# Cross-attention scores as three rounded products, denominators in quarters, and a new last stage in a decoder layer

## The edit

The keys and queries of the cross-attention are stored as a rounded part (`hi`) and the rest (`lo`), both in the format float32r, and a score is the sum of three products, hi·hi, hi·lo and lo·hi, each for four heads in turn. Scores run two steps ahead of the values, and a step's twelve matmuls signal once. There are eight buffers for exponentials. VectorE adds 2048 columns in one instruction, takes the reciprocal of the denominators and multiplies. A matmul with ones over 512 columns becomes four over 128 columns, one in each of four steps. The last block is a function of its own without the sums' way through DRAM, with two sets of input buffers, four of output, and the bias `bout` added by a matmul. `exact_attention` follows the new layouts.

```diff
+                    sp.wait_ge(s_klo, GROUPS * n + GROUPS)
                     for g in range(GROUPS):
-                        sp.wait_ge(s_k, GROUPS * n + g + 1)
-                        sp.dma_start(k2_dram[GROUPS * b + g, :, bass.ds(jc * HALF, HALF)], k_sb[:, g, :]).then_inc(s_kst, 16)
+                        for i, part in enumerate((k_hi, k_lo)):
+                            sp.dma_start(k2_dram[GROUPS * b + g, i].rearrange("h q t -> (h q) t")
+                                         [:, bass.ds(jc * HALF, HALF)], words(part[:, g, :])).then_inc(s_kst, 16)
...
+                    dve.wait_ge(s_kst, 128 * n + 128)
+                    for g in range(GROUPS):
+                        dve.wait_ge(s_khi, GROUPS * n + g + 1)
+                        dve.tensor_tensor(k_lo[:, g, :], ps[g][:], k_hi[:, g, :].bitcast(F32),
+                                          ALU.subtract).then_inc(s_klo, 1)
...
-                            pe.wait_ge(s_k, GROUPS * n + GROUPS)
+                            pe.wait_ge(s_klo, GROUPS * n + GROUPS)
...
-        k_sb = [sb(f"d_k{i}", [P, L]) for i in range(2)]
-        q_sb = [sb(f"d_q{i}", [P, N]) for i in range(2)]
+        k_hi, k_lo = ([sb(f"d_k{c}{i}", [P, L], F32R) for i in range(2)] for c in ("hi", "lo"))
+        q_hi, q_lo = ([sb(f"d_q{c}{i}", [P, N], F32R) for i in range(2)] for c in ("hi", "lo"))
         v_sb = [sb(f"d_v{i}", [P, JT, P]) for i in range(2)]
-        NP = 4
+        NP = 8
...
-        on_pe = [7, 13]
+        PAIR_STEPS = 2 * 2 * STEPS
+        on_pe = [6, 11]
+        QUARTER = HALF // 4
...
             def load(it, par):
-                sp.dma_start(k_sb[par][:], k2_dram[it]).then_inc(s_k[par], 16)
-                sp.dma_start(q_sb[par][:], q2_dram[it]).then_inc(s_q[par], 16)
+                for c, (k, q) in enumerate(((k_hi, q_hi), (k_lo, q_lo))):
+                    sp.dma_start(words(k[par][:]), k2_dram[it, c].rearrange("h q t -> (h q) t")).then_inc(s_kq[par], 16)
+                    sp.dma_start(words(q[par][:]), q2_dram[it, c].rearrange("h q t -> (h q) t")).then_inc(s_kq[par], 16)
                 sp.dma_start(v_sb[par][:], v2_dram[it]).then_inc(s_v[par], 16)
...
+            def scores(i, par, s, nth=None, first=False):
                 f, j = divmod(s, JT)
                 if s == 0:
-                    pe.wait_ge(s_k[par], 16 * nth)
-                    pe.wait_ge(s_q[par], 16 * nth)
-                for pair in range(2):
-                    q = 2 * s + pair
-                    if q >= NS:
-                        pe.wait_ge(s_pr, exps_done(it, q - NS))
-                    elif not first:
-                        pe.wait_ge(s_pr, exps_done(it - 1, max(r for r in range(2 * STEPS) if r % NS == q)))
-                    for h in range(2):
-                        own = slice((2 * pair + h) * DK, (2 * pair + h + 1) * DK)
-                        last = pe.matmul(sc_ps[q % NS][:, h * HALF:(h + 1) * HALF], k_sb[par][own, j * P:(j + 1) * P],
-                                         q_sb[par][own, f * HALF:(f + 1) * HALF], start=True, stop=True)
-                    last.then_inc(s_sc, 1)
...
+            def ones_quarter(source, k, start, stop):
+                cols = slice(k * QUARTER, (k + 1) * QUARTER)
                 for h in range(4):
-                    last = pe.matmul(den_ps[32 * h:32 * h + 32, :], ones[:], acc[f][:, h * HALF:(h + 1) * HALF],
-                                     start=False, stop=True, skip_group_check=True)
-                last.then_inc(s_den, 1)
-            def body(i, last):
+                    last = pe.matmul(den_ps[32 * h:32 * h + 32, cols], ones[:],
+                                     source[:, h * HALF + k * QUARTER:h * HALF + (k + 1) * QUARTER],
+                                     start=start, stop=stop, skip_group_check=True)
+                return last
+            def probs_quarter(it, f, at):
+                for first in on_pe:
+                    k = at - first
+                    if 0 <= k < 4:
+                        if at == on_pe[0]:
+                            pe.wait_ge(s_dsb, NH * it + f + 2)
+                        last = ones_quarter(probs[(JT * f + first) % NP], k, at == on_pe[0], False)
+                        if k == 3:
+                            last.then_inc(s_pd, 1)
+            def sums_quarter(it, f, k):
+                if k == 0:
+                    pe.wait_ge(s_acc, added(it, f, on_dve[-1]))
+                last = ones_quarter(acc[f], k, False, k == 3)
+                if k == 3:
+                    last.then_inc(s_den, 1)
...
+                    for s in range(STEPS):
+                        if s + 2 < STEPS:
+                            scores(i, par, s + 2)
+                        elif not (last and par == 1):
+                            scores(i + par, 1 - par, s + 2 - STEPS, nth=i + 1 + par)
+                        values(i, par, s, i + 1)
+                        f, at = divmod(s, JT)
+                        probs_quarter(it, f, at)
+                        if at < 4 and f == 1:
+                            sums_quarter(it, 0, at)
+                        if at < 4 and f == 0 and not (first and par == 0):
+                            sums_quarter(it - 1, 1, at)
...
+                act.wait_ge(s_sc, STEPS * it + s + 1)
+                act.wait_ge(s_pv, STEPS * it + s + 1)
+                if bj in on_pe:
+                    act.wait_ge(s_pd, NH * len(on_pe) * (before + 1) + len(on_pe) * bf + on_pe.index(bj) + 1)
+                else:
+                    act.wait_ge(s_acc, added(before, bf, bj))
...
+                dve.wait_ge(s_pr, exps_done(i, group(par, s, 1)))
+                if j == 1:
+                    dve.wait_ge(s_dsb, NH * it + f + 1)
+                    dve.tensor_tensor(acc[f][:], probs[(s - 1) % NP][:], probs[s % NP][:], ALU.add).then_inc(s_acc, 1)
+                else:
+                    dve.wait_ge(s_acc, added(it, f, on_dve[on_dve.index(j) - 1]))
+                    dve.tensor_tensor(acc[f][:], acc[f][:], probs[s % NP][:], ALU.add).then_inc(s_acc, 1)
...
-                dve.tensor_copy(den_sb[f][:], den_ps[:]).then_inc(s_dsb, 1)
-            with dve.Fori(0, ITS) as it:
-                for j in on_dve:
-                    add(it, 0, j)
-                collect(it, 0)
-                add(it, 1, on_dve[0])
-                collect_sums(it, 0)
-                for j in on_dve[1:]:
-                    add(it, 1, j)
-                collect(it, 1)
-                collect_sums(it, 1)
+                dve.reciprocal(den_sb[f][:], den_ps[:]).then_inc(s_dsb, 1)
+                dve.wait_ge(s_osb, NH * it + f + 3)
+                dve.wait_ge(s_dsb, NH * it + f + 3)
+                dve.tensor_tensor(o_sb[f][:], o_sb[f][:], den_sb[f][:], ALU.mult).then_inc(s_quot, 1)
...
+            def low_queries(n, g):
+                if g == 0 and n >= 1:
+                    dve.wait_ge(s_qst, 16 * 2 * GROUPS * n)
+                dve.wait_ge(s_qhi, GROUPS * n + g + 1)
+                dve.tensor_tensor(q_lo[:, g, :], z_ps[g % 2][:], q_hi[:, g, :].bitcast(F32),
+                                  ALU.subtract).then_inc(s_qlo, 1)
...
+def feed_forward(nc, sem, attn_dram, w, res_dram, ident, ones, ffn_tiles, s_small, out):
...
+            load(0)
+            load(1)
+            for n in range(CHUNKS):
+                if n + 2 < CHUNKS:
+                    load(n + 2)
+                if n >= 1:
+                    store(n - 1)
+            store(CHUNKS - 1)
...
+            for n in range(CHUNKS):
+                residual(n, 0)
+                if n + 1 < CHUNKS:
+                    low(n + 1, 0)
+                residual(n, 1)
+                if n >= 2:
+                    for t in range(TC):
+                        result(n - 2, t)
+                if n + 1 < CHUNKS:
+                    low(n + 1, 1)
+                if n >= 1:
+                    low_transposed(n - 1)
+                residual(n, 2)
+                if n >= 1:
+                    for j in range(4):
+                        gather(n - 1, j)
+                residual(n, 3)
+                variance(n)
+                if n >= 1:
+                    for j in range(4, HH):
+                        gather(n - 1, j)
+                normalise(n)
+            for t in range(TC):
+                result(CHUNKS - 2, t)
+            low_transposed(CHUNKS - 1)
+            for j in range(HH):
+                gather(CHUNKS - 1, j)
+            for t in range(TC):
+                result(CHUNKS - 1, t)
...
+            def outputs(n):
+                if n == 0:
+                    pe.wait_ge(s_pick, 3)
+                pe.wait_ge(s_g, HH * (n + 1))
+                for t in range(TC):
+                    pe.matmul(x_ps[t][:], pick[:], bout_parts[:], start=True, stop=False)
+                    pe.matmul(x_ps[t][:], g_sb[:, n % 2, t * P:(t + 1) * P], wo2[:], start=False, stop=True).then_inc(s_f, 1)
+            for n in range(CHUNKS):
+                project(n, 0)
```

(186 more changed lines are left out.)

666 lines of the change are left out of this document (330 added, 336 removed).

## The computation

```python
x = x + attention(layernorm(x))                 # 16 heads of 64, q and k normalised
q = layernorm(x) @ w_q.T; k = ctx @ w_k.T; v = ctx @ w_v.T     # 16 heads of 32
a = softmax(where(mask == 0, -1e9, (q / 32 ** 0.5) @ k.T))
x = x + (a @ v) @ w_o.T
s = layernorm(x) @ Win + bin_                   # 64 units
g = (relu(s[..., None] * W1 + b1) * W2).sum(-1) + b2           # 16 hidden values per unit
x = x + g @ Wout + bout
```

## Baseline

| | |
|---|---|
| median of three runs | 2074.2 us (2070.83 to 2078.05) |
| the profiled execution | 2076.75 us, span 2075.0 us |
| TensorE busy | 1842.4 us (89%) |
| VectorE busy | 1263.2 us (61%) |
| ScalarE busy | 1097.1 us (53%) |
| GpSimd busy | 205.3 us (10%) |
| mean granted TensorE clock | 0.953 |

### Profiler output for the unedited kernel

How to read it: one execution, slowest core, us unless ns; L and a number is a source line. 1 busy time by engine, 2 the same in 40 slices (tenths; PEclk the granted TensorE clock), 3 DMA queues, 4 the chain that set the end, 5 groups by cost and what they waited for, 6 DMA issues and landing times. The chain is left out here.

```text
span 2075.0 us, 31315 instructions
## 1 busy us (share of the span) xinstructions
PE 1842.4 (89%) x10816; PEld 1013.9 (49%) x10816; DVE 1263.2 (61%) x1484; ACT 1097.1 (53%) x1379; POOL 205.3 (10%) x115
## 2 busy tenths in 40 slices
PE   5799999999999999599937887999999999996754
PEld 4666666666666664377736673222222222221632
DVE  6355555555555556344426644887877878875685
ACT  2355555555555556343311224877877878874222
POOL 1111111111111110000005310000000000000421
PEclk9899999999999999799969998999999999998977
DMA  3000000000000000566799713011011011001621
GB/s 112 1 26 11 27 10 25 10 25 20 25 16 20 25 11 12 194 218 222 244 232 205 180 66 138 7 62 57 6 62 57 6 62 57 6 11 43 174 65 56
DMA packets 91827, 145.59 MB, mean 70 GB/s; under 512 B 9040, under 2 KB 55120, under 8 KB 89680
## 3 DMA queue, kind: packets, MB, share of 16 engines
q1 hardware_dynamic: 91728, 144.23, 22.9%
HBM read 101.74 MB, written 42.47 MB: 70 GB/s over the span
## 5 line engine op out<-in xcount | busy, mean ns | idle before, releaser
L1408 ACT ACTIVATE d_p<-d_sc 128x1024 f32<-128x1024 f32 x512 | 496.4, 1022 | 138.5 <-PE d_sc L1342 126.6
L1434 DVE TENSOR_TENSOR d_acc<-d_acc,d_p 128x1024 f32<-128x1024 f32 x384 | 443.3, 1220 | 86.8 <-ACT d_p L1408 86.7
L1342 PE MATMUL d_sc<-d_q,d_k 32*128 32x512 f32 x2048 | 332.7, 647 | 21.7 <-ACT d_p L1408 8.4
L543 ACT ACTIVATE probs<-sc_ps 128x1024 f32<-128x1024 f32 x256 | 248.3, 1022 | 93.7 <-PE sc_ps L445 80.4
L1354 PE MATMUL d_ops<-d_p,d_v 128*32 128x512 f32 x2048 | 274.2, 608 | 1.2 <-ACT d_p L1408 1.2
L645 DVE TENSOR_TENSOR pacc<-pacc,probs 128x1024 f32<-128x1024 f32 x192 | 226.4, 1221 | 41.6 <-ACT probs L543 41.6
L456 PE MATMUL o_ps<-probs,qkv 128*64 128x512 f32 x1024 | 247.7, 605 | 0.0
L1342 PEld LDWEIGHTS d_sc<-d_q,d_k 32*128 32x128 f32 x2048 | 113.5, 184 | 242.9 <-ACT d_p L1408 125.7
L609 DVE TENSOR_REDUCE ss<-sq 128x8 f32<-128x512 f32 x64 | 43.9, 686 | 252.3 <-ACT qkv L527 252.3
L418 PE MATMUL m_ps<-w_hi,xnT_hi 128*128 128x384 f32 x512 | 181.3, 354 | 12.9 <-DVE klo L630 8.4
L420 PE MATMUL m_ps<-w_hi,xnT_lo 128*128 128x384 f32 x512 | 174.7, 341 | 0.0
(11 more groups left out here) (175 smaller groups left out, 2354.3 us busy)
## 6 DMA issues: line engine op xcount, KB each, us to landing
c_mask<-mask SPq DMA_DIRECT2D x34, 512.0 KB, 5.3
c_raw<-ctxT SPq DMA_DIRECT2D x10, 1024.0 KB, 7.6
attnT_dram<-o_sb SPq DMA_DIRECT2D x16, 512.0 KB, 2.7
k_dram<-c_k SPq DMA_DIRECT2D x32, 256.0 KB, 7.4
v_dram<-c_v SPq DMA_DIRECT2D x32, 256.0 KB, 4.7
boraw<-attnT_dram SPq DMA_DIRECT2D x8, 1024.0 KB, 18.7
brbc<-rsum_dram SPq DMA_DIRECT2D x16, 512.0 KB, 18.3
d_k<-k_dram SPq DMA_DIRECT2D x8, 1024.0 KB, 5.0
```

Of the source, the lines that this page charges most:

```text
L543: act.activation(probs[j % 2][f][:], sc_ps[f][:], ACT.Exp, scale=DH ** -0.5).then_inc(s_pr, 1)
L1342: last = pe.matmul(sc_ps[q % NS][:, h * HALF:(h + 1) * HALF], k_sb[par][own, j * P:(j + 1) * P], q_sb[par][own, f * HALF:(f + 1) * HALF], ...
L1408: act.activation(probs[s % NP][:, pair * 2 * HALF:(pair + 1) * 2 * HALF], sc_ps[q % NS][:], ACT.Exp, scale=DK ** -0.5).then_inc(s_pr, 1)
L1434: dve.tensor_tensor(acc[f][:, cols], acc[f][:, cols], probs[s % NP][:, cols], ALU.add).then_inc(s_acc, 1)
```

## Expected

The prediction took TensorE to bound the cross-attention before and VectorE after the change; 2074 - 50 (cross-attention) - 35 (last block) + 14 (keys and queries) gave about 2003 us, range 1965 to 2040.

## On the chip

Change in run time: -2.8%.

The changed kernel takes 2018.3 us (median of four runs, 2011.68 to 2022.68) where the kernel before, run four times beside it, takes 2076.12 us: a ratio of 0.972, 95% interval 0.9688 to 0.9752, 58 us less. The profiled execution took 2011.68 us with a span of 2009.8 us; it is the fastest of the four, so the traces differ by 65.2 us where the medians differ by 57.8.

The account below looks back on a forecast made before the run.

Parts of the forecast that it names:

- Four heads side by side: Cross-attention scores: if four heads overlap as well as two, three rounded products take 0.7 us, about 0.8 with the start.
- The way in which the kernel would have become slower: Cross-attention scores: rounded products of four heads do not overlap, 61 us a half, kernel near 2350 us; slower given 0.05.
- VectorE as the new limit: Cross-attention: VectorE becomes the longest at 36 us a half, against TensorE's 34 and ScalarE's about 31.
- waits that tie the three engines: Cross-attention half: waits between TensorE, VectorE and ScalarE lift VectorE's 36 us to some 37.
- The cross-attention, a gain of about 50 us: Sixteen halves fall from about 640 us to 592, a gain of about 50 us.
- The last block, 35 us less: Last block, about 175 us long: without the sums' way through DRAM and with more buffers, 35 us less.
- 14 us against it: Twice the bytes of keys and queries: some 6 us before the first score, 8 us in the blocks making them.

## Looking back

### Why the prediction was right, and where its numbers were off

The kernel became 57.8 us faster (2076.1 to 2018.3 us), and the main cause is two gains of about the same size, each shown by a run. The new last block alone, put into the kernel before with the softmax division left out, made it 36.6 us faster (2039.1 us). In the changed kernel, float32 scores in place of the three rounded products cost 34.5 us (2052.8 against 2018.3). Against these stand 13.8 us by which the first exponential of the cross-attention comes later, read from the two traces. 36.6 + 34.5 - 13.8 is 57.3 us, and 57.8 were measured; the match is closer than the method deserves, since the split of the matmuls with ones into quarters (9.7 us when undone) and the reciprocals that now stand in the cross-attention (16 us when replaced by copies) are also in it with opposite signs, and costs that lie beside other limits do not simply add.

In what follows a half is the 16 steps over 512 queries of one group of heads; the cross-attention has sixteen.

Point by point, with 2003 us predicted and 2018.3 measured:

- **Four heads side by side: right.** The prediction took the 0.23 us between rounded products of two heads as the price for four. The changed kernel's products of four heads stand 0.23 us apart, and scores and start take 0.90 us from the first product to the values, where about 0.8 were forecast. For a half TensorE was forecast at 34 us and is busy 34.0 (544.71 / 16). The way in which the kernel would have become slower, products of heads one after the other, did not occur; the 2350 us given for it do not follow from its own terms, which add up to about 2390 (16 halves of 61 us in place of 37, on 2003). The page "FP8 and Floating Point Precision" of the Trainium skill says in its section "TensorE Precision Notes" that a true float32 matmul makes four passes through the array; three products against four passes give an estimate, by the page's figure, of 0.75. The traces agree in direction: from the first score to the values, three rounded products take 0.90 us and one float32 product 1.08 us, a ratio of 0.83, and the measured ratio decides.
- **VectorE as the new limit: half of the truth.** The prediction summed VectorE to 36 us a half, 37 with waits. That sum was good: the reciprocal, forecast at twice 1.753 us, took 3.36, the adds come every 2.32 us for the 2.4 forecast, and VectorE's own 34.9 us with 1.0 of waits for the denominators and 0.2 for exponentials are the 36.19 us measured. But when a copy took the place of the reciprocal, 2.7 us less VectorE work a half gave only 0.94 us (2002.3 us), since a second limit stands there that the prediction had hidden in "waits that tie the three engines": the loop in which the next scores wait for an exponential to free their buffer and the next exponential waits for the scores, 2.18 us a step, 34.9 us a half. ScalarE was counted at its busy 31 us, and the 0.24 us in each step in which it waits for scores were not. One product in place of three, with the reciprocal kept, gave nothing (2024.0 us); both reliefs at once took the kernel to 1969.0 us. That the forecast length held although it left this loop out was luck: the loop happens to be as long as VectorE's own work, and a longer one would have set the half by itself.
- **The cross-attention, a gain of about 50 us: mis-sized.** 592 us were forecast and 588.1 measured, so the new length was right in size. The old one was not: it was put at 640 us, 40 a half, from a window that held other work as well, and is 627.6, 38.97 a half. The gain in the traces is 39.5 us. This term is the one that was mis-sized, by 10 us.
- **The last block, 35 us less: right in size.** The prediction gave two reasons, no more way through DRAM for the sums and more buffers, but no sum for the 35 us. The traces give 39.4 us, the run with this part alone 36.6. Of the 39.4 us, 9.6 lie ahead of the first matmul of the projection (23.0 before, 13.4 after), where the sums no longer go through DRAM; 18.4 between the first and the last projection matmul (99.7 against 81.2), and 11.4 behind it (50.8 against 39.4). Behind it the last results waited for output buffers in the kernel before (two stores of results, 2.06 and 2.02 us, stand on the chain that ended last), and no longer do. What gave the rest of the 11.4 and the 18.4 us, the largest piece, was not taken apart; over the whole block GpSimd fell from 37.76 to 5.62 us busy and VectorE from 110.58 to 85.93.
- **14 us against it: right in size.** 6 us more before the first score and 8 in the blocks that make keys and queries were forecast. The last square of a query ends at 1263.2 us before and 1272.0 us after, 8.9 later, and the first exponential follows 10.7 us after it before and 15.6 us after it now, 4.9 more; TensorE's wait for the loads ahead of the first scores grew from 7.9 to 11.9 us. How the 8.9 us divide between VectorE's subtraction and the doubled stores no run shows.
- **The rest.** The terms of the traces, -39.5, -39.4 and +13.8, give -65.1 us, which is, but for rounding, the 65.2 us between the two spans. The other 7 us between that and the medians are the scatter of runs: the profiled execution of the changed kernel was the fastest of four that spread over 11 us. Differences of a few tenths of a microsecond a half between two traces lie within that scatter (11 us are 0.7 a half).

What stays open: how much of the gain comes from running the scores two steps ahead and from eight buffers. Neither was undone by itself; with float32 scores the half is 38.25 us, against 38.97 before with the old order and float32 scores; the 0.7 us between them are what all of the new order, the adds of 2048 columns and the reciprocals came to together there. Open, too, is the 1.0 us a half for which VectorE stands still ahead of the reciprocal: it is placed behind the fourth step's add, when the last quarter of the sums is not yet done. Placed one add later it might not wait. No run tried it; the run with a copy for the reciprocal came down to 35.25 us a half and no further, so about 0.9 us a half is the most to be had by an estimate from it.

### What to carry to other kernels

When a change takes one engine off the limit, list every cycle that could come next, not only the busy time of every engine: here a dependence loop between two engines that were 93% and 85% busy set the same pace as VectorE's own work. Take the length of the stretch before from the first and last start of one instruction that comes once per round, not from a window cut by eye; the mis-sized gain came from there. To find out whether two limits lie side by side, relieve each alone and then both: 16 us less with VectorE's division gone, no gain (6 us more) with two of three score products gone, and 49 us less with both gone is a result that no single limit gives.

### What the runs showed of the hardware that was not expected

With two of the three score products left out, less work for TensorE made the kernel no faster (2024.0 us against 2018.3) and its clock lower. After a wait of 5.40 us for VectorE's copy at the border of a half the granted clock was 0.50, that is 1.2 of 2.4 GHz, for the 3 us that the window shows, and the value matmuls of a step took 1.93 us in place of 1.06. In the changed kernel, where two more products fill the same time, TensorE waited 1.1 us at that place on average (12.8 us in 12 waits) and the clock over the halves stayed at 1.00. The reciprocal costs (3358 - 1753) / 256 = 6.3 ns a column between 256 and 512 columns, and the same between 8 columns (203 ns, in the self-attention) and 256; against 1.1 ns a column for an add of 2048 columns (2292 ns).
